# Attention scores kept negated, so that their minima serve as the exponentials' bias without a scaling instruction

## The edit

The weights of the queries are centred with the operands of the subtraction swapped, so queries and scores come out with the other sign. The factor 1/sqrt(32) goes into the inverse deviation, as (32 (var + eps))^-0.5, by a second operation in an instruction that was there. The mask adds +1e30 in place of -1e30, the maxima become minima, and the exponentials take them as bias with a scale of -1. The instruction of line 728 and its semaphore are gone; the exponentials wait for the reduction itself.

```diff
-NEG = -1e30
+FAR = 1e30
...
-                pool.tensor_scalar(var, var, EPS, None, ALU.add).then_inc(ln1_eps, 1)
+
+                pool.tensor_scalar(var, var, EPS, float(DK), ALU.add, ALU.mult).then_inc(ln1_eps, 1)
...
-                    act.wait_ge(shift_done, 2 * m + e // 2 + 1)
+                    act.wait_ge(peaked, 2 * m + e // 2 + 1)
...
-                                                scale=DK ** -0.5, accum_out=total[:, m % 2, h:h + 1])
+                                                scale=-1.0, accum_out=total[:, m % 2, h:h + 1])
...
-            nc.vector.tensor_tensor(xin[:, :, :], xin[:, :, :], A[:, 0, :].unsqueeze(1).broadcast_to([P, KC, D]),
+
+            nc.vector.tensor_tensor(xin[:, :, :], A[:, 0, :].unsqueeze(1).broadcast_to([P, KC, D]), xin[:, :, :],
                                     ALU.subtract).then_inc(wq_centred, 1)
...
-                nc.vector.tensor_reduce(top, scores, AX.X, ALU.max).then_inc(peaked, 1)
-                dve.wait_ge(peaked, 2 * m + h + 1)
-                nc.vector.tensor_scalar(top, top, -DK ** -0.5, None, ALU.mult).then_inc(shift_done, 1)
+                nc.vector.tensor_reduce(top, scores, AX.X, ALU.min).then_inc(peaked, 1)
...
-        "mask": np.tile(np.where(np.tril(np.ones((SQ, SQ), bool)), 0.0, NEG).astype(np.float32), (1, HC)),
+        "mask": np.tile(np.where(np.tril(np.ones((SQ, SQ), bool)), 0.0, FAR).astype(np.float32), (1, HC)),
```

More of the change, by code:

```diff
@@ L183, in attention @@
         v_in = [sem(f"v_in{i}") for i in range(2)]
-        S_full, masked, peaked, shift_done, exped, inverted, normed = (sem(s) for s in
-            ("S_full", "masked", "peaked", "shift_done", "exped", "inverted", "normed"))
+        S_full, masked, peaked, exped, inverted, normed = (sem(s) for s in
+            ("S_full", "masked", "peaked", "exped", "inverted", "normed"))
         PV_full, y_hi, y_lo = sem("PV_full"), sem("y_hi"), sem("y_lo")
```

## The computation

```python
q, k, v = LN(x) @ WQ.T, ctx @ WK.T, ctx @ WV.T         # split into 16 heads
scores = einsum('bhqd,bhkd->bhqk', q, k) / sqrt(32)    # causal mask: -inf above the diagonal
attn = softmax(scores, axis=-1)
x = x + (attn @ v) @ Wfc.T + bfc
x = x + experts(LN(x))                                 # top-k tokens of each expert, GELU-gated, plus a shared one
```

## Where the time went without the edit

| | |
|---|---|
| time, median of 3 runs | 1766.93 us (1765.86 to 1767.38) |
| the profiled execution | 1766.76 us, span 1765.2 us |
| busy over the span: TensorE, VectorE, ScalarE, GpSimd | 96%, 49%, 44%, 26% |
| TensorE busy in 100 to 200, 200 to 300, 300 to 400, 400 to 500 us | 94.86, 94.34, 95.48, 81.92 us |
| TensorE's granted clock in the same stretches | 0.97, 0.97, 0.98, 0.93 |
| VectorE busy in the same stretches | 71.14, 74.16, 68.55, 64.52 us |
| TensorE busy in 700 to 900 us (feed-forward) | 199.06 of 200 us |
| the scaling instruction (line 728), 64 of them: shortest, median, longest | 170, 172, 2774 ns |

### Its profile

How to read it: one execution, slowest core, us unless ns; L and a number is a source line. 1 busy time by engine, 2 the same in 40 slices (tenths; PEclk the granted TensorE clock), 3 DMA queues, 4 the chain that set the end, 5 groups by cost and what they waited for, 6 DMA issues and landing times.

```text
span 1765.2 us, 29598 instructions
## 1 busy us (share of the span) xinstructions
PE 1694.6 (96%) x10896; PEld 1537.8 (87%) x10896; DVE 869.5 (49%) x1383; ACT 776.2 (44%) x2064; POOL 453.2 (26%) x516
## 2 busy tenths in 40 slices
PE   7899999999779999999999999999999999999997
PEld 6787888788568999999999999999999999999996
DVE  5677667767633332222245545555454555545441
ACT  4766666666633211111144444444444444444441
POOL 3445445544450040000011112201222220121111
PEclk9999999999889999999999999999999999999999
DMA  6354444434361142222145555545555554555521
GB/s 212 90 139 130 117 130 130 134 113 160 103 222 51 68 75 72 72 72 87 56 156 168 160 155 158 147 143 154 154 160 155 159 144 142 154 154 160 155 42 18
DMA packets 143389, 223.82 MB, mean 127 GB/s; under 512 B 40522, under 2 KB 78398, under 8 KB 143294
## 3 DMA queue, kind: packets, MB, share of 16 engines
q1 hardware_dynamic: 126494, 183.93, 33.5%
q0 software_dynamic: 16800, 38.60, 9.9%
HBM read 170.32 MB, written 45.60 MB: 122 GB/s over the span
## 4 chain that ended last, share of the span: by engine, by line
PE 70%; DVE 1%; ACT 1%; issue 0%; POOL 0%
PE psG L81 8%; PE psG L83 8%; PE psG L82 8%; PE psU L81 8%; PE psU L83 8%; PE psU L82 8%; PE psY L81 7%; PE psY L82 7%; PE psY L83 7%; PE psY L1273 1%; DVE h_lo L88 0%; DVE hg L1458 0%; ACT h_hi L1319 0%; ACT hg L1345 0%; POOL out L1189 0%
## 5 line engine op out<-in xcount | busy, mean ns | idle before, releaser
L1345 ACT ACTIVATE hg<-psG 128x384 f32<-128x384 f32 (+1 forms) x192 | 95.3, 496 | 599.6 <-PE psU L83 599.6
L1458 DVE TENSOR_TENSOR hg<-psU,hg 128x384 f32<-128x384 f32 (+1 forms) x192 | 108.1, 563 | 458.2 <-ACT hg L1345 458.2
L598 ACT ACTIVATE probs<-probs,peak 100x100 f32<-100x100 f32 x512 | 186.0, 365 | 127.5 <-DVE peak L728 127.5
L81 PE MATMUL psY<-dn_hi,h_hi 128*128 128x512 f32 x584 | 229.5, 393 | 1.8 <-DVE h_lo L88 1.8
L83 PE MATMUL psY<-dn_hi,h_lo 128*128 128x512 f32 x584 | 230.6, 395 | 0.0
L82 PE MATMUL psY<-dn_lo,h_hi 128*128 128x512 f32 x584 | 230.1, 394 | 0.0
L1175 POOL DMA_INDIRECT xg<-after_attention_normed,idx_gather x48 | 49.0, 1021 | 549.3 <-PE psY L1273 534.9
L88 DVE TENSOR_TENSOR gu_lo<-gu_raw,gu_hi 128x1024 fp32r<-128x1024 f32 x135 | 165.6, 1226 | 46.1 <-ACT gu_hi L1319 46.1
L88 DVE TENSOR_TENSOR h_lo<-hg,h_hi 128x384 fp32r<-128x384 f32 (+1 forms) x192 | 108.3, 564 | 122.0 <-ACT h_hi L1319 122.0
L1319 ACT ACTIVATE h_hi<-hg 128x384 fp32r<-128x384 f32 (+1 forms) x192 | 101.6, 529 | 128.4 <-DVE hg L1458 128.4
L482 POOL TENSOR_TENSOR probs<-probs,total 100x800 f32<-100x800 f32 x64 | 97.5, 1524 | 215.9 <-DVE total L733 215.9
(11 more groups left out here) (173 smaller groups left out, 3903.3 us busy)
## 6 DMA issues: line engine op xcount, KB each, us to landing
gu_raw<-in_wgu SPq DMA_DIRECT2D x135, 512.0 KB, 4.3
dn_raw<-in_wdn SPq DMA_DIRECT2D x136, 256.0 KB, 3.1
xin<-in_x SPq DMA_DIRECT2D x32, 200.0 KB
xres<-in_x SPq DMA_DIRECT2D x25, 256.0 KB, 3.0
after_attention<-x SPq DMA_DIRECT2D x25, 256.0 KB, 2.3
after_attention_normed<-xn SPq DMA_DIRECT2D x25, 256.0 KB, 2.6
normed_turned_hi<-x2T_hi SPq DMA_DIRECT2D x25, 256.0 KB, 2.7
normed_turned_lo<-x2T_lo SPq DMA_DIRECT2D x25, 256.0 KB, 2.9
```

The lines of the kernel that those rows point to most:

```text
L81: nc.tensor.matmul(out, lhs.hi[li], rhs.hi[ri], start=first, stop=False)
L598: last = nc.scalar.activation(scores, scores, ACT.Exp, bias=peak[:, m % 2, h:h + 1], scale=DK ** -0.5, accum_out=total[:, m % 2, h:h + 1])
L1345: nc.scalar.activation(hg[:, f % 2, 0:n], G[f % 2][:, 0:n], ACT.Gelu).then_inc(gelu_done, 1)
L1458: nc.vector.tensor_tensor(hg[:, f % 2, 0:n], U[f % 2][:, 0:n], hg[:, f % 2, 0:n], ALU.mult)\
```

## A guess before measuring

TensorE was taken to bound the kernel, so only its idle time could come back: 3.6 us, 2 us and perhaps half of at most 1.7 us, partly overlapping, about 5 us in sum. Forecast 1762 us, range 1755.5 to 1766.5.

## Timing with the edit

Faster: a run takes 0.76% less time than it did.

The changed kernel takes 1754.41 us (1752.24 to 1754.51, 4 runs) against 1767.16 us (1765.86 to 1768.98, 4 runs) of the kernel before: a ratio of 0.9924, with a 95% interval of 0.9907 to 0.9941. The gain is 12.75 us. The profiled execution has a span of 1752.8 us, 12.4 us less than before.

A forecast was written before the change was run, and what follows sets the result against it.

The forecast's parts named there:

- the instruction is held by GpSimd: VectorE in attention: the scaling instruction, worth 0.17 us, lasts as long as a GpSimd operation starting with it, 1.08 beside 1.06 us.
- this reaches TensorE through yT_lo: TensorE's nine waits for yT_lo in attention, 18.2 us, behind exponentials and scaling: each about 0.4 us shorter, 3.6 us.
- VectorE's copies of the turned probabilities give 2 us: TensorE waits 6.1 us for these copies, behind the scaling in VectorE's list; a third of that, 2 us, comes back.
- the last steps of attention give up to half of 1.7 us: Last five steps, paced by latencies: two instructions a step at 0.17 us, at most 1.7 us, perhaps half counting.
- The step that failed: TensorE in attention: its work is unchanged, so only its idle time can be given back, in sum about 5 us.
- The way to the other side: Attention: earlier exponentials and copies only move TensorE's stall, the granted clock falls a little earlier; time about 1769 us.

## Looking back

### Why the prediction was right about the way and wrong about the size

The main cause, outright: the multiplication that scaled the maxima, 0.17 us of work, was held on VectorE for 1.1 to 2.8 us in 18 of its 64 instances, beside running instructions of GpSimd. In five steps this stretched a wait of TensorE to 1.75 to 2.8 us, and with the end of each such wait TensorE's granted clock fell from 2.4 to 1.2 GHz. Without the multiplication the waits are 1.2 to 1.4 us and the clock holds from 58 to 435 us. (After 435 us, towards the end of attention, the clock falls in every version.) With the multiplication alone put back the kernel took 1767.3 us against 1768.2 before and 1754.4 after the change; put back in just the five steps ahead of those waits it took 1765.8 us, against 1766.4 of the kernel before beside it.

- **That the instruction is held by GpSimd** was forecast from 1.08 us beside a GpSimd operation of 1.06 us, and is right. With another kind of instruction in its place, behind the same wait, each took 0.16 us at all times and the kernel 1750.9 us. The Trainium skill (SBUF — State Buffer, "SBUF: two separate sides") says that VectorE and GpSimd share one pair of SBUF ports as an exclusive lock, which VectorE's two-port modes need, and that the loser blocks fully. The trace agrees in that the multiplication was blocked, for up to 2.77 us with 0.17 us of work; that it uses such a mode no run here shows.
- **That this reaches TensorE through yT_lo** was right and sized too small: nine waits shortened by 0.4 us each, 3.6 us. They lost 5.7 us (18.2 to 12.5). The mean delay of 605 ns of all multiplications was used, but the waits sat behind the most delayed ones: 1.75 to 1.36, 2.80 to 1.36, 2.08 to 1.31, 2.68 to 1.23 and 2.21 to 1.42 us.
- **That VectorE's copies of the turned probabilities give 2 us** was wrong: the six waits that it was worked out from went from 6.1 to 6.0 us, and one more, of 0.46 us, went away.
- **That the last steps of attention give up to half of 1.7 us** does not show: the traced steps 27 to 31 (of 0 to 31) are together 0.7 us longer after the change, with a fall of the clock of 6.8 us in step 30 where the one of before lasted 3.4 us.
- **The step that failed** is "TensorE's own work stays as it is. So it can only give back idle time of TensorE." The amount of work stayed, but not its speed. The kernel before spent 20.5 us between 86 and 353 us at 1.2 GHz, in five stretches, and the changed kernel none. With the idle stretches filled by extra matmuls, and the multiplication left in, the kernel took 1760.5 us against 1768.2, and its steps behind the waits became 7.4 us shorter. The profile of before gave the sign of it, a granted clock of 0.97 to 0.98 from 100 to 400 us where TensorE is 95% busy.
- **The way to the other side** (earlier work only moves the stalls, and the granted clock falls a little earlier) had the clock with the wrong sign for the main part: shorter idle stretches made it hold. Two falls did lengthen the changed kernel's trace, one from 50 to 57 us that the trace of before lacks, and the longer one in step 30. They are not shown to come from the change: the early one is also in the kernel of before with the idle stretches filled, which is the same up to step 4, and the longer late one is also there with the multiplication put back.
- **The sum.** Worked out from the two traces, from the second mask of step 0 to that of step 31, the changed kernel is 13.2 us shorter. TensorE's idle time there is 7.1 us less (30.7 to 23.6): 5.7 us in the waits for yT_lo, 0.6 for the turned probabilities and 0.8 in other short waits. The time in which it was not idle is 9.5 us less at and behind the five waits, 2.5 us more in step 2 with the early fall and 1.3 us more in step 30; about 0.3 us less is spread over the other steps. The rest of the execution is 0.8 us longer, which leaves the 12.4 us of span. So idle time alone, which the prediction put at about 5 us, gave 7.1, and the clock, which it put at nothing, gave 9.5 behind the waits.

### What to carry to other kernels

When TensorE is the bound, count an idle stretch twice: once for itself, and once for the clock that may fall behind it. Here about 1 us more of waiting in each of five places came with 9.5 us of slower matmuls, and filling those waits with extra matmuls alone won back 7.4 us in four of the places. Look at the longest instances of a small instruction and not at its mean: ten of 64, put back alone, cost the whole gain. A small VectorE operation whose time grows to that of a GpSimd operation beside it can be cured by another kind of instruction in the same place, without removing it: here a reduction over an axis of one element, with 1750.9 us for the kernel.

### What the runs showed of the hardware that had not been expected

- TensorE's granted clock fell behind single waits of 1.75 to 2.8 us in a stream in which TensorE was about 95% busy, and not behind waits of 1.23 to 1.42 us between 58 and 435 us. The Trainium skill (TensorE: Matmul & The Clock Gate, "What's actually happening") says that the clock is set by how busy TensorE has been recently; the trace agrees, with the falls at 86.6, 158.3, 219.8, 291.4 and 349.5 us against waits that ended at 86.1, 159.0, 218.3, 290.5 and 348.9 us. The fall at 158.3 begins inside its wait.
- Not every fall follows from the kernel's instructions alone. The kernel before and its filled version are the same up to step 4, yet the trace of the filled one shows the clock down from 50 to 57 us and that of before does not. In the same way the changed kernel's trace has this fall, and that of its version with the multiplication in five steps, the same up to step 3, has not. What decides this was not tried.
- A VectorE multiplication of 100 x 8 elements lasted 1.08 us beside one GpSimd operation and 2.77 us beside three in a row, so it can be held for more than one of them. By the records it was not the later of the two: it began at 149.34 us and GpSimd's first at 149.35. Reductions of 100 x 800 and of 100 x 8 x 1 never grew (981 and 166 ns at most in all traces).
